# Two row groups and two output groups in one attention unit: the second layer's self and cross attention

## The chip, the cores and the metric

The kernel runs on all eight cores of one Trainium2 chip, each core with two of the sixteen samples; nothing passes between the cores. The metric is the device time in microseconds (us) of the slowest core; less is better.

## The reference, cut to what matters

The model is a decoder of two layers on x of shape (16, 128, 256). Each layer is self attention, cross attention to a context, and an MLP, each added to x after a layer norm. The change lies in the second layer's two attentions:

```python
# self attention "a1": 16 heads of 16, rotary embedding, causal
att = jnp.einsum('bhqd,bhkd->bhqk', rope(q), rope(k)) / sqrt(16)
att = softmax(where(causal, att, -inf), axis=-1)
y   = jnp.einsum('bhqk,bhkd->bhqd', att, v)          # then y @ Wo.T + bo
# cross attention "c1": 32 heads of 8 in 8 groups of 4 heads that share k and v, causal and padding mask
scores = jnp.einsum('bnghd,bmgd->bnghm', q, k) / sqrt(8)
attn   = softmax(where(masks, scores, -inf), axis=-1)
out    = jnp.einsum('bnghm,bmgd->bnghd', attn, v)    # then out @ w_o.T + b_o
```

## The kernel before, in words

The kernel is one program of sections, one after another: the first layer's recurrent attention (to about 593 us of the profiled execution), its cross attention (prefix c0, `layer0_cross`), its MLP, then `causal_attention` called twice, for the second layer's self attention (prefix a1) and cross attention (prefix c1), and last a mixture-of-experts MLP. All data is fp32; a fp32 product is two passes on TensorE, and the profile shows each pass as a record of its own (a transpose is one pass).

`causal_attention` (L1385) keeps queries and keys transposed: 32 channels of one sample lie in one of four row groups (SBUF partitions 32j to 32j+31) of one of two column blocks c. Such 32 channels hold `per_block` heads: two in a1, four in c1. `k_spread` holds the keys once for each head of the block, zero in the other heads' rows, so one product of 32 rows gives the scores of several heads side by side.

The work of a section is cut into **units of four heads**: eight units in a1, sixteen in c1, half of them for each sample. A unit passes through six steps:

1. `scores(u)` on TensorE (L1607 to L1619): in a1 two products of 32 rows by 256 columns, blocks c = 0 and 1 of the same row group j; in c1 one product of 32 rows by 512 columns. They fill one bank of PSUM; three banks take turns, so `scores(u)` waits until unit u-3 has been read.
2. `negate(u)` on VectorE (L1493): four operations (L1499) that scale, mask, move the scores to SBUF and keep the least value.
3. `exp` on ScalarE (L1580), four operations with sums.
4. `turn(u)` on TensorE (L1621): four transposes 128x128 (L1626).
5. `copy_out(u)` on VectorE (L1507): one copy of 128x512 out of PSUM.
6. `weigh(u)` on TensorE (L1629): four value products (L1636), each with weights of 128 rows by 32 columns from `v_pad`, so that its output lies in one of four output groups (PSUM partitions 32j to 32j+31). In a1 and c1 all four of a unit have the same j.

Each engine has its own instruction queue, worked in order; what orders the work is the loop over `step`. TensorE at each step does `scores(step + 2)`, `turn(step)`, `weigh(step - 2)` (L1676 to L1682). When a sample's units are through, `turn_recip(n)` (L1641) transposes the reciprocals of the softmax sums, `divide(n)` on VectorE scales the output, `project_out(n)` (L1650) multiplies with the output weights, and `add_out(n)` (L1522) adds to x. Both samples' reciprocals and output products use bank 0, so `turn_recip(1)` waits for `add_out(0)` (L1645).

The first layer's cross attention c0 is built in the same way, with other shapes. In it `weigh` (L1340) issues two value products into one output group and then two into the next, its scores (L1317) are two products of 32 rows by 256 columns of one pass each in one row group, and its transposes are L1328.

Of the kernel before, what the change touches and what calls it, by code (L numbers as in the profile page):

```python
# [19 lines left out]
ALU = mybir.AluOpType  # L20
# [4 lines left out]
B_ALL, T, D = 16, 128, 256  # L25
B = B_ALL // CORES
N_TOK = B * T
P = 128
KT = D // P
# [1355 lines left out]
def causal_attention(nc, g, prefix, heads, hd, rope, kv_from_ctx, w, t):  # L1385
# [15 lines left out]

    if per_block == 2:
        unit_blocks = [[(0, j), (1, j)] for j in range(4)]
    else:
        unit_blocks = [[(c, j)] for c in range(KT) for j in range(4)]
    per_sample = len(unit_blocks)
    UNITS = [(n, blk) for n in range(B) for blk in unit_blocks]
    NU = len(UNITS)
    Q, K = 0, 1

    def heads_of(blk):
        return [(i * per_block + k, c, j, k) for i, (c, j) in enumerate(blk) for k in range(per_block)]

    with ExitStack() as st:
# [32 lines left out]
        p_av = [g.banks[1], g.banks[5]]  # L1447
        p_recip, p_out = g.banks[0][:, 0:D], g.banks[0][:, D:2 * D]
        p_scores, p_turned = [g.banks[2], g.banks[3], g.banks[4]], [g.banks[6], g.banks[7]]

# [7 lines left out]
        with nc.Block() as block:  # L1458
# [14 lines left out]
            def _(dve):  # L1473
# [19 lines left out]
                def negate(u):  # L1493

                    n, _ = UNITS[u]
                    dve.wait_ge(scored, u + 1)
                    m = mask[:, n, :] if kv_from_ctx else w.causal[:, :]
                    for i in range(unit_heads):
                        ins = dve.tensor_tensor_reduce(probs[:, u % 3, i], p_scores[u % 3][:, i * T:(i + 1) * T], m,  # L1499
                                                       -scale, 3.0e38, ALU.add, ALU.min, low[:, u % 3, i:i + 1])  # L1500
                    ins.then_inc(negated, 1)
# [20 lines left out]
                def add_out(n):  # L1522
                    dve.wait_ge(out_psum, n + 1)
                    dve.tensor_tensor(g.x[:, n, :], g.x[:, n, :], p_out, ALU.add).then_inc(added, 1)

# [32 lines left out]
            def _(act):  # L1558
# [15 lines left out]
                for step in range(NU + 4):  # L1574
                    if step < NU:
                        n, blk = UNITS[step]
                        act.wait_ge(negated, step + 1)
                        for i, c, j, k in heads_of(blk):
                            head = (4 * c + j) * per_block + k
                            ins = act.activation(probs[:, step % 3, i], probs[:, step % 3, i], ACT.Exp, bias=low[:, step % 3, i:i + 1],  # L1580
                                                 scale=-1.0, accum_out=sums[:, n, head:head + 1])
                        ins.then_inc(expd, 1)
                    for n in finish(step - 3):
                        act.wait_ge(recip_turned, n + 1)
                        act.copy(recipT[:, n], p_recip.rearrange("p (c t) -> p c t", c=KT)).then_inc(recipT_done, 1)

            @block.tensor
            def _(pe):
# [18 lines left out]
                def scores(u):  # L1607
                    n, blk = UNITS[u]
# [20 lines left out]
                def weigh(u):  # L1629

                    n, blk = UNITS[u]
# [3 lines left out]
                    for i, c, j, k in heads_of(blk):  # L1635
                        ins = pe.matmul(p_av[n][32 * j:32 * j + 32, c * T:(c + 1) * T],  # L1636
                                        v_pad[:, n, 4 * c + j, 32 * k:32 * k + 32], probsT[:, u % 2, i, :],
                                        start=(k == 0), stop=(k == per_block - 1))
                    ins.then_inc(weighed, 1)

                def turn_recip(n):  # L1641
                    pe.wait_ge(widened, n + 1)
                    if n > 0:

                        pe.wait_ge(added, n)  # L1645
                    for c in range(KT):
                        ins = pe.transpose(p_recip[:, c * T:(c + 1) * T], recip_wide[:, n, c * P:(c + 1) * P], g.ident[:, :])
                    ins.then_inc(recip_turned, 1)

                def project_out(n):  # L1650
                    pe.wait_ge(yT_done, n + 1)
                    o = p_out
                    bias = t["a1_bias_vo"][0:1, D:2 * D] if rope else t["c1_bias_o"][0:1, :]
# [466 lines left out]
```

## Time and profile before

| | us |
|---|---|
| device time, median of 3 runs | 1012.01 |
| device time, lowest and highest | 1010.61, 1022.35 |
| span of the profiled execution, first to last instruction, slowest core (core 3) | 1009.6 |
| spans of the eight cores in it | 998.0 to 1009.6 |
| TensorE busy, share of the span | 743.6 (74%) |
| VectorE, ScalarE, GpSimd busy | 650.7, 298.8, 366.9 |

The page gives no other time of the profiled execution than its span; the span of its slowest core is 2.4 us below the median of the timed runs and 1.0 below the lowest. The profiler's page names each group of instructions by its line, engine and operation, by the buffers it writes and reads (`a_` is a1 here, `c_` is c1 or, on L1317 to L1340, c0), and by its shapes. PE is TensorE's matmul side, PEld its weight loads, DVE VectorE, ACT ScalarE, POOL GpSimd. In a timeline each line gives start and busy time in us, and how many records were merged; a bracket behind it gives the idle time of the engine just before and what ended it. A TensorE record's time contains the run through the array, so the step from one group's start to the next one's is the better measure of what a group costs. PEclk (or "clock") is the clock granted to TensorE: 1.00 is 2.4 GHz and 0.50 is 1.2 GHz.

### The profile page before, as it was taken

What the parts mean: (1) busy time and instruction counts of PE and PEld (TensorE: products, weight loads), DVE (VectorE), ACT (ScalarE), POOL (GpSimd) and SP (SyncE); (2) the same over time, 40 slices, a digit from 0 to 9 for tenths busy, and PEclk for the clock granted to TensorE, in tenths of its full rate; (3) what the DMA queues carried; (4) which work ended last, traced back from release to release, by engine and by line L of the source; (5) the groups of instructions that cost most, each with busy time, mean ns of one, the idle gap of its engine ahead of it and who ended that gap; (6) DMA issues with size and microseconds to landing.
All of it is one profiled execution on the core that took longest, in us unless ns stands there. A gap on an engine that the chain in (4) does not pass through costs nothing. (4 is left out here: it accounts for less than half of the span.)

```text
span 1009.6 us, 11557 instructions; the slowest of 8 cores (998.0 to 1009.6 us)
## 1 busy us (share of the span) xinstructions
PE 743.6 (74%) x3538; PEld 562.3 (56%) x3538; DVE 650.7 (64%) x1744; ACT 298.8 (30%) x836; POOL 366.9 (36%) x497
## 2 busy tenths in 40 slices
PE   5877787236778777767765545999797888938998
PEld 4666565224666665656552234666586554526776
DVE  1999999948788888888886915655312543623222
ACT  2655445411222222222222403534210414501110
POOL 0566656674566556666551632800000010000000
PEclk9978888555555555555555887555698676967999
DMA  4232222042222221222211029000390000000000
GB/s 105 80 86 80 69 69 69 8 140 63 53 51 54 53 53 42 54 52 52 47 31 60 1 58 232 1 1 1 108 330 1 1 1 0 1 20 0 1 1 11
DMA packets 22472, 53.99 MB, mean 53 GB/s; under 512 B 6117, under 2 KB 9703, under 8 KB 21480
## 3 DMA queue, kind: packets, MB, share of 16 engines
q1 hardware_dynamic: 22410, 53.25, 20.1%
q8 instruction: 29, 0.48, 0.2%
q14 instruction: 33, 0.27, 0.1%
HBM read 51.93 MB, written 1.44 MB: 53 GB/s over the span
## 5 line engine op out<-in xcount | busy, mean ns | idle before, releaser
L991 PEld LDWEIGHTS bank<-a_dots,a_pastT 16*128 16x128 f32 (+6 forms) x448 | 102.9, 325 | 15.5 <-issue 11.6
L484 DVE SCALAR_TENSOR_TENSOR a_acc<-a_raw,a_scalars,a_acc 128x256 f32<-128x256 f32 x144 | 108.8, 808 | 1.2
L991 PE MATMUL bank<-a_dots,a_pastT 16*128 16x32 f32 (+6 forms) x448 | 108.7, 393 | 0.0
L930 PE MATMUL bank<-a_xnT,a_wbuf 128*128 128x256 f32 x384 | 97.2, 416 | 2.0 <-ACT a_xnT L816 2.0
L930 PEld LDWEIGHTS bank<-a_xnT,a_wbuf 128*128 128x128 f32 x384 | 81.2, 215 | 15.1 <-ACT a_xnT L816 2.4
L984 PE MATMUL bank<-g_ident,a_past 128*128 128x128 f32 x224 | 57.9, 427 | 26.3 <-ACT a_past L862 26.3
L956 PE MATMUL bank<-g_ident,a_xnT 128*64 128x128 f32 (+1 forms) x64 | 25.3, 448 | 64.5 <-DVE a_xnT L577 64.3
L714 POOL TENSOR_TENSOR a_xnT<-a_xnT,a_raw 128x64 f32<-128x64 f32 (+2 forms) x48 | 21.8, 454 | 111.4 <-PE bank L968 111.4
L984 PEld LDWEIGHTS bank<-g_ident,a_past 128*128 128x128 f32 x224 | 45.3, 228 | 28.9 <-ACT a_past L862 28.3
L968 PE MATMUL bank<-a_acc,a_xn 64*128 64x128 f32 (+1 forms) x128 | 49.7, 499 | 15.0 <-ACT a_xn L853 14.5
L569 DVE TENSOR_TENSOR a_beta<-a_beta 128x48 f32<-128x48 f32 (+2 forms) x192 | 54.6, 284 | 6.6
L562 DVE TENSOR_TENSOR a_beta<-a_wbuf,a_beta 128x48 f32<-128x48 f32 (+2 forms) x192 | 49.6, 259 | 11.4 <-DVE a_beta L554 0.5
L868 ACT COPY a_pastT<-bank 16x512 f32<-16x512 f32 (+6 forms) x56 | 32.5, 580 | 78.5 <-PE bank L984 78.5
L1827 DVE TENSOR_TENSOR e_hidden<-e_gated,bank 128x256 f32<-128x256 f32 x28 | 11.8, 421 | 63.2 <-PE bank L1888 63.1
L853 ACT COPY a_xn<-bank 64x128 f32<-64x128 f32 (+1 forms) x64 | 15.1, 263 | 124.6 <-PE bank L956 124.6
L943 PE MATMUL bank<-a_k,a_kb 128*32 128x32 f32 x256 | 10.5, 231 | 56.3 <-POOL a_kb L677 56.3
L968 PEld LDWEIGHTS bank<-a_acc,a_xn 64*128 64x128 f32 (+1 forms) x128 | 32.1, 311 | 32.2 <-ACT a_xn L853 28.4
L672 POOL TENSOR_TENSOR a_q<-a_acc,a_raw 128x256 f32<-128x256 f32 x16 | 21.0, 1313 | 76.9 <-ACT a_raw L823 76.9
L956 PEld LDWEIGHTS bank<-g_ident,a_xnT 128*64 128x64 f32 (+1 forms) x64 | 8.7, 166 | 71.1 <-DVE a_xnT L577 57.4
L1193 DVE COPY c_probsT<-bank 128x512 f32<-128x512 f32 x32 | 22.1, 692 | 37.4 <-PE bank L1340 36.8
L1291 ACT ACTIVATE w_moe_up<-w_moe_up,c_low 128x256 f32<-128x256 f32 x64 | 32.1, 502 | 42.8 <-DVE c_low L1184 42.8
L943 PEld LDWEIGHTS bank<-a_k,a_kb 128*32 128x32 f32 x256 | 6.5, 125 | 65.4 <-POOL a_kb L677 62.5
(291 smaller groups left out, 1830.8 us busy)
## 6 DMA issues: line engine op xcount, KB each, us to landing
a_rows<-near_groups SPq DMA_DIRECT2D x64, 256.0 KB, 4.6
a_wbuf<-in_a_w SPq DMA_DIRECT2D x16, 641.0 KB, 5.4
w_moe_gate<-in_e_wg SPq DMA_DIRECT2D x1, 3584.0 KB, 15.1
w_moe_up<-in_e_wu SPq DMA_DIRECT2D x1, 3584.0 KB, 25.4
g_moe_down<-in_e_wd SPq DMA_DIRECT2D x1, 3584.0 KB, 33.3
a_sums<-in_m_codes SPq DMA_DIRECT2D x16, 192.0 KB, 3.3
w_moe_gate<-in_m_scales SPq DMA_DIRECT2D x24, 128.0 KB, 7.3
a_dots<-in_a_wo SPq DMA_DIRECT2D x1, 2048.0 KB, 9.4
```

The source lines that it names most:

```text
L484: ins = dve.scalar_tensor_tensor(acc[p][:, c], raw[p][:, c, :, j:j + T], scalar(h, 4 * c + j), acc[p][:, c], ALU.mult, ALU.add)
L562: solving[b].rise(dve.tensor_tensor(step_prod[b][:, i:], wn[:, i:N - 1, 0, i, :], bcast(un[:, i, :], 1, N - 1 - i), ALU.mult))
L569: solving[b].rise(dve.tensor_tensor(un[:, i + 1:], un[:, i + 1:], step_prod[b][:, i:], ALU.subtract))
L714: aged[b].rise(pool.tensor_tensor(old, old, bcast(in_group[b][:, g, 1, N - 1], 1, g * N), ALU.mult))
L868: past_out.rise(act.copy(pastT[0:(m + 1) * CH, q % 2], p_past[q % 2][0:(m + 1) * CH, :] .rearrange("p (h v) -> p h v", h=4)))
L930: ins = pe.matmul(o, lhsT, xnT[:, c, :], start=(c == 0), stop=(c == KT - 1))
L956: ins = pe.transpose(p_group[b][0:rows, k * P:(k + 1) * P], aged_u[:, b].rearrange("p i h -> p (i h)")[:, k * P:k * P + rows], g_ident)
L968: ins = pe.matmul(p_group[b][:, 2 * P:3 * P], aged_uT[0:rows, b, k], spaced[b][0:rows, :, x:x + N], start=(k == 0), stop=(k == len(both) - 1))
L984: ins = pe.transpose(p_past[q % 2][:, i * P:(i + 1) * P], past[:, b, h, :], g.ident[:, :])
L991: ins = pe.matmul(p_y0[:, h * 2 * CH:(h + 1) * 2 * CH], pastT[0:k, q % 2, i, :], dots[0:k, b, h, :, k:k + CH], start=True, stop=True)
L1193: dve.tensor_copy(probsT[:, u % 2], p_turned[u % 2][:, :].rearrange("p (h c t) -> p h c t", h=2, c=2))\
L1291: ins = act.activation(probs[:, step % 3, h], probs[:, step % 3, h], ACT.Exp, bias=low[:, step % 3, h:h + 1], scale=-1.0, accum_out=sums[: ...
```

## The change

A unit still has four heads, and the number of units stays, but its heads are now two from each of two row groups of one column block: row groups 2·pair and 2·pair+1, heads `first` and `first + 1` of each. The scores are two products of 32 rows by 256 columns, one for each row group, and each goes to a bank of its own. Two pairs of banks take turns, so `scores(u)` now waits for unit u-2. The value products run in the order of `heads_of`: output group 2·pair, 2·pair+1, 2·pair, 2·pair+1. The reciprocals and the output product of a sample move to the free half of the bank that holds its outputs, and the wait of `turn_recip(1)` goes. The diff, with index changes on VectorE and ScalarE that alter no operation's size or count left out:

```diff
-    if per_block == 2:
-        unit_blocks = [[(0, j), (1, j)] for j in range(4)]
-    else:
-        unit_blocks = [[(c, j)] for c in range(KT) for j in range(4)]
-    per_sample = len(unit_blocks)
-    UNITS = [(n, blk) for n in range(B) for blk in unit_blocks]
+    unit_heads_of = [(c, pair, first) for c in range(KT) for pair in range(2) for first in range(0, per_block, 2)]
+    per_sample = len(unit_heads_of)
+    UNITS = [(n, *x) for n in range(B) for x in unit_heads_of]
...
-    def heads_of(blk):
-        return [(i * per_block + k, c, j, k) for i, (c, j) in enumerate(blk) for k in range(per_block)]
+    def heads_of(c, pair, first):
+
+        return [(2 * a + i, c, 2 * pair + a, first + i) for i in range(2) for a in range(2)]
...
-        p_recip, p_out = g.banks[0][:, 0:D], g.banks[0][:, D:2 * D]
-        p_scores, p_turned = [g.banks[2], g.banks[3], g.banks[4]], [g.banks[6], g.banks[7]]
+        p_recip = p_out = [p_av[n][:, D:2 * D] for n in range(B)]
+        p_scores, p_turned = [[g.banks[2], g.banks[3]], [g.banks[4], g.banks[0]]], [g.banks[6], g.banks[7]]
...
-                    if u >= 3:
-                        pe.wait_ge(negated, u - 2)
-                    width = BANK // len(blk)
-                    for i, (c, j) in enumerate(blk):
-                        rows = slice(32 * j, 32 * j + 32)
-                        ins = pe.matmul(p_scores[u % 3][:, i * width:(i + 1) * width], qT[rows, c, n * T:(n + 1) * T],
-                                        k_spread[rows, n, c, :, :], start=True, stop=True)
+                    if u >= 2:
+                        pe.wait_ge(negated, u - 1)
+                    for a in range(2):
+                        rows = slice(32 * (2 * pair + a), 32 * (2 * pair + a) + 32)
+                        ins = pe.matmul(p_scores[u % 2][a][:, 0:2 * T], qT[rows, c, n * T:(n + 1) * T],
+                                        k_spread[rows, n, c, first:first + 2, :], start=True, stop=True)
...
-                    if n > 0:
-
-                        pe.wait_ge(added, n)
```

## Rows read from the trace of the kernel before

**Rows 1.** Spans and granted clocks of two of the eight cores

```profile
core 0: 1002.8 us, clock 0.693
...
core 3: 1009.6 us, clock 0.694
```

**Rows 2.** Core 3: windows (start:end length, PE, PEld, DVE, ACT, POOL busy, PEclk, DMA)

```profile
626.90:715.60 88.70, 84.42 (x425) 54.63 (x426) 51.73 (x171) 38.72 (x135) 25.10 (x11) 0.50 0.02 8
715.60:718.90 3.30, 2.39 (x29) 1.56 (x28) 1.83 (x5) 0.00 (x0) 0.00 (x0) 0.99 0.00 0
838.50:859.00 20.50, 18.93 (x53) 9.47 (x54) 8.01 (x52) 11.22 (x56) 0.00 (x0) 0.50 0.00 0
859.00:893.10 34.10, 32.48 (x182) 19.46 (x182) 19.17 (x92) 15.54 (x74) 0.00 (x0) 1.00 0.00 1
860.00:880.00 20.00, 20.00 (x112) 11.80 (x112) 13.18 (x74) 12.06 (x58) 0.00 (x0) 1.00 0.01 1
```

**Rows 3.** Core 3: TensorE timeline, three units of a1 (start, busy us, x records)

```profile
800.35 1.92 PE L1636 MATMUL bank<-a_probsT,a_v_pad 128*32 128x128 f32 x8
802.20 2.07 PE L1617 MATMUL bank<-a_k_spread,a_qT 32*128 32x256 f32 x4
804.20 1.11 PE L1626 MATMUL bank<-g_ident,a_probs 128*128 128x128 f32 x4
805.24 1.92 PE L1636 MATMUL bank<-a_probsT,a_v_pad 128*32 128x128 f32 x8
...
809.06 1.06 PE L1636 MATMUL bank<-a_probsT,a_v_pad 128*32 128x128 f32 x8
810.05 1.13 PE L1617 MATMUL bank<-a_k_spread,a_qT 32*128 32x256 f32 x4
811.11 0.66 PE L1626 MATMUL bank<-g_ident,a_probs 128*128 128x128 f32 x4
811.70 1.06 PE L1636 MATMUL bank<-a_probsT,a_v_pad 128*32 128x128 f32 x8
```

**Rows 4.** Core 3: TensorE timeline, the first layer's cross attention (c0)

```profile
692.64 1.08 PE L1340 MATMUL bank<-c_probsT,w_moe_up 128*32 128x128 f32 x8
693.65 0.79 PE L1317 MATMUL bank<-c_parts 32*128 32x256 f32 x2
...
710.29 0.79 PE L1317 MATMUL bank<-c_parts 32*128 32x256 f32 x2
```

**Rows 5.** Core 3: TensorE timeline, start of a1 and of c1

```profile
789.40 1.15 PE L1617 MATMUL bank<-a_k_spread,a_qT 32*128 32x256 f32 x12 [0.86 <-DVE a_k_spread L1489]
793.21 1.11 PE L1626 MATMUL bank<-g_ident,a_probs 128*128 128x128 f32 x4 [2.66 <-ACT a_probs L1580]
...
836.12 1.13 PE L1617 MATMUL bank<-c_k_spread,c_qT 32*128 32x512 f32 x6 [0.68 <-ACT c_qT L1563]
```

**Rows 6.** Core 3: timeline, end of a1 and of c1

```profile
817.97 1.13 PE L1655 MATMUL bank<-w_a_wo,a_yT 128*128 128x256 f32 x4
...
820.33 0.41 PE L1647 MATMUL bank<-g_ident,a_recip_wide 128*128 128x128 f32 x2 [0.60 <-DVE g_x L1524]
...
824.99 0.42 DVE L1524 TENSOR_TENSOR g_x<-g_x,bank 128x256 f32<-128x256 f32 x1 [3.31 <-PE bank L1656]
...
884.61 0.66 PE L1626 MATMUL bank<-g_ident,c_probs 128*128 128x128 f32 x4
...
892.90 0.42 DVE L1524 TENSOR_TENSOR g_x<-g_x,bank 128x256 f32<-128x256 f32 x1 [1.85 <-PE bank L1656]
```

**Rows 7.** Core 0: timeline, first score group and last addition of a1 and of c1

```profile
785.02 1.15 PE L1617 MATMUL bank<-a_k_spread,a_qT 32*128 32x256 f32 x12 [0.86 <-DVE a_k_spread L1489]
...
823.93 0.42 DVE L1524 TENSOR_TENSOR g_x<-g_x,bank 128x256 f32<-128x256 f32 x1 [1.85 <-PE bank L1656]
...
835.19 1.13 PE L1617 MATMUL bank<-c_k_spread,c_qT 32*128 32x512 f32 x6 [0.68 <-ACT c_qT L1563]
...
887.34 0.42 DVE L1524 TENSOR_TENSOR g_x<-g_x,bank 128x256 f32<-128x256 f32 x1 [1.85 <-PE bank L1656]
```

More of the change, by code:

```diff
@@ L1493, in negate @@
                 def negate(u):
-                    n, _ = UNITS[u]
+                    n = UNITS[u][0]
                     dve.wait_ge(scored, u + 1)
@@ L1498, in negate @@
                     for i in range(unit_heads):
-                        ins = dve.tensor_tensor_reduce(probs[:, u % 3, i], p_scores[u % 3][:, i * T:(i + 1) * T], m,
+                        ins = dve.tensor_tensor_reduce(probs[:, u % 3, i], p_scores[u % 2][i // 2][:, i % 2 * T:(i % 2 + 1) * T], m,
                                                        -scale, 3.0e38, ALU.add, ALU.min, low[:, u % 3, i:i + 1])
@@ L1523, in add_out @@
                     dve.wait_ge(out_psum, n + 1)
-                    dve.tensor_tensor(g.x[:, n, :], g.x[:, n, :], p_out, ALU.add).then_inc(added, 1)
+                    dve.tensor_tensor(g.x[:, n, :], g.x[:, n, :], p_out[n], ALU.add).then_inc(added, 1)
                 norm.statistics(dve)
@@ L1575, in _ @@
                     if step < NU:
-                        n, blk = UNITS[step]
+                        n, *x = UNITS[step]
                         act.wait_ge(negated, step + 1)
-                        for i, c, j, k in heads_of(blk):
+                        for i, c, j, k in heads_of(*x):
                             head = (4 * c + j) * per_block + k
@@ L1584, in _ @@
                         act.wait_ge(recip_turned, n + 1)
-                        act.copy(recipT[:, n], p_recip.rearrange("p (c t) -> p c t", c=KT)).then_inc(recipT_done, 1)
+                        act.copy(recipT[:, n], p_recip[n].rearrange("p (c t) -> p c t", c=KT)).then_inc(recipT_done, 1)
             @block.tensor
@@ L1607, in scores @@
                 def scores(u):
-                    n, blk = UNITS[u]
+                    n, c, pair, first = UNITS[u]
                     if u == 0:
@@ L1629, in weigh @@
                 def weigh(u):
-                    n, blk = UNITS[u]
+                    n, *x = UNITS[u]
                     if u == 0:
@@ L1634, in weigh @@
                     pe.wait_ge(turned_out, u + 1)
-                    for i, c, j, k in heads_of(blk):
+                    for i, c, j, k in heads_of(*x):
                         ins = pe.matmul(p_av[n][32 * j:32 * j + 32, c * T:(c + 1) * T],
@@ L1642, in turn_recip @@
                     pe.wait_ge(widened, n + 1)
[L1643 to L1645 removed]
                     for c in range(KT):
[L1647 removed]
+                        ins = pe.transpose(p_recip[n][:, c * T:(c + 1) * T], recip_wide[:, n, c * P:(c + 1) * P], g.ident[:, :])
                     ins.then_inc(recip_turned, 1)
@@ L1651, in project_out @@
                     pe.wait_ge(yT_done, n + 1)
-                    o = p_out
+                    o = p_out[n]
                     bias = t["a1_bias_vo"][0:1, D:2 * D] if rope else t["c1_bias_o"][0:1, :]
```

## The prediction, made before the changed kernel was run

> **What bounds the kernel now.** I read the spans of the cores first: core 3 ends last at 1009.6 us, core 0 is a typical one at 1002.8 [rows 1]. The sections follow one another, so what a1 and c1 take stands on the path whole. On core 3 a1 runs from its first scores at 789.40 to its last addition at 825.41, 36.0 us [rows 5, 6], and c1 from 836.12 to 893.32, 57.2 us. On core 0 they take 39.3 and 52.6 us [rows 7]. Together that is 93.2 and 91.9 us of some 1010.
>
> The windows say who bounds in there, and that it depends on TensorE's clock. In c1 from 860 to 880 us TensorE is busy 20.00 us of 20, VectorE 13.18, ScalarE 12.06 [rows 2]. The clock was at 0.50 from 838.5 to 859 and at 1.00 afterwards; nothing else about the units differs.
>
> The timeline prices a unit. At the low clock one takes 4.89 us (800.35 to 805.24): value products 1.85, scores 2.00, transposes 1.04. At the full clock it takes 2.64 (809.06 to 811.70): 0.99, 1.06, 0.59 [rows 3]. The groups stand close together, with no wait for another engine between them, so a unit costs what TensorE takes for it. c1's units stream the same: two passes of 512 columns instead of four of 256, and the first group of three units takes 1.13 us in c1 against 1.15 in a1 [rows 5].
>
> **The change part by part.** *Scores.* The counts of columns stay in a1 (four passes of 256) and in c1 (two of 512 become four of 256), but two passes now lie in one row group and two in another. That row groups run side by side the trace of before shows at the start of a1: there three units in three row groups are issued at once, and their 12 records take 1.15 us, as long as the 4 records of one unit later, 1.13, at the same full clock [rows 3, 5]. So the new group costs what two passes cost one after another. At the low clock half the columns take what all of them take at the full one, 1.06, and a little more for what does not shrink with the clock; I take 1.1 instead of 2.00. Bounds: 1.06, and 2.00 if nothing overlaps. The 32 more matmul records of c1 and their weight loads fall under the other row group's stream.
>
> *Value products.* Eight passes now alternate between two output groups. c0 does the same with two groups, and its 8 records take from 692.64 to 693.65, 1.01 us at the low clock [rows 4], against 1.85 in a1 for the same shape. I take 1.01; bounds 0.99 (half of the columns, by the full-clock row) and 1.85.
>
> *Transposes* stay: 1.04. So a unit at the low clock falls from 4.89 to 1.04 + 1.1 + 1.01 = 3.15 us. VectorE and ScalarE need 13.18 and 12.06 us in 20 us or 7.6 units, 1.73 and 1.59 for one, and stay hidden.
>
> *The new wait.* `scores(u)` needs `negate(u-2)` instead of u-3. Behind it in TensorE's queue stand `turn(u-2)` and `weigh(u-4)`. At 3.15 us a unit, 6.3 us lie between the starts of the scores u-2 and u; the former take 1.1 and their negation about 1 (four reads, within VectorE's 1.73), so 4 us are left. At the full clock about 2 are left. Only `scores(2)` used to be issued at once and must now wait for `negate(0)`; that falls into the 2.66 us in which TensorE idles before the first transposes [rows 5]. Cost nothing. Instead the first unit's scores are two passes deep and not four, half of 1.15 less the run through the array: 0.4 us earlier, in both sections. The change of banks moves no other operation; one wait goes in a1: `turn_recip(1)` idled 0.60 us for `add_out(0)` [rows 6]. In c1 that addition was long done.
>
> *The clock.* This decides the sum. Will the changed units get the full clock, as those of before did after a while? The nearest rows are c0's: the same transposes, value products that overlap in two output groups, short scores of 32 rows. There TensorE was busy 84.42 us of 88.70, and the clock was 0.50 throughout. It came back at 715.6 [rows 2], 4.5 us after the last scores (710.29 + 0.79, [rows 4]), when transposes and value products alone were left. The units of before, with no overlap, got it while scores still ran. The changed unit is c0's in kind, so I choose: low until some 4 us after the last scores of each section, then full. The slowest core counts, and one core that stays low is enough.
>
> The Trainium skill says (TensorE: Matmul & The Clock Gate, Part 4) that transposes do not count as busy in the way other matmuls do. Their share of a unit rises here, from 1.04 of 4.89 to 1.04 of 3.15; the rule thus also speaks for the low clock, and no row separates it from the overlap.
>
> **The sum, for core 3.** a1: start to first transposes 3.81, now 3.4. Six transposes groups, five scores, four value groups at the low clock: 6.24 + 5.5 + 4.04 = 15.8. Then, still low, transposes, values, the reciprocal's two transposes (about 0.5), transposes, values: 4.6. Two last value groups at the full clock, the second behind its copy: 1.3. From the first output product to the end 7.44 before [rows 6]; less 0.6 for the wait, less 1.2 because the second output product then fell to the low clock, which by this timing it escapes: 5.6. Sum 30.7 instead of 36.0.
>
> c1: 3.4; 14 transposes groups, 13 scores, 12 value groups and a reciprocal: 14.56 + 14.3 + 12.1 + 0.5 = 41.5. The output product of the first sample, 1.76 at the full clock (817.97 to 819.73, the idle time before 820.33), mostly low: 2.6. From 884.61 to the end 8.7 before [rows 6], all at the full clock, less half of four value groups, 4 × 0.44: 6.9. Sum 54.4 instead of 57.2.
>
> So core 3 gains 5.3 + 2.8 = 8.1 us. Core 0 gains 8.6 in a1 and loses 1.8 in c1, where it had the full clock after 10 us: 6.8. The units get shorter by a third at the low clock, but lose the full one: 24 units give back little. The slowest core goes from 1009.6 to 1001.5, and the time, 2.4 above the span as the median of the runs is, to **1004 us**. Its own range: ±1.5 for the scores' 1.1, ±2 for the moment at which the clock returns, ±3 for where c1's projections and the last MLP meet the clock and for which core ends last: 998 to 1010.
>
> **Rivals.**
>
> *A: the clock rises as before.* For it: c1's units of before did get it, at 859, and the changed ones keep TensorE as busy. Against it: c0. A unit at the full clock would be 0.59 + 0.6 + 0.55 = 1.74, level with VectorE's 1.73; I take 1.8. With c1 low for three units only, as on core 0: 3.4 + 6.3 + 11 × 1.8 + 0.3 + 1.76 + 6.9 = 38.5, or 18.7 us less than before on core 3 and 14.1 on core 0. With a1 as in the sum: 989 us. The rule of the Trainium skill that TensorE kept busy without gaps gets its full clock (TensorE: Matmul & The Clock Gate, "Why this matters for your kernels") would bring this out; c0's 95% busy at 0.50 speaks against the rule.
>
> *B: the clock stays low to the end of c1.* The tails, output products and projections then run low too. a1: 3.4 + 15.8 + 4.6 + 2.0 + 3.5 + 5.1 = 34.4. c1: 3.4 + 41.5 + 3.5 + 6.1 + 5.6 = 60.1. Together 94.5 against 93.2 and 91.9, and up to 3 for the projections between them: about 4 slower, 1016 us. It decides the sign as soon as the clock fails to return in either section's end. Against it: c0's end, where it did.
>
> *C: only one of the two halves overlaps.* The value products of both groups read the same rows, the scores the same shapes; if one half stays serial, a low unit is 4.0 us. c1: 54.4 + 12 × 0.84 = 64.5; a1: 30.7 + 5 = 35.7; in all 7 to 8 slower, 1020. If neither overlaps, the units are those of before: 1012. Against both: [rows 4, 5].
>
> **How the numbers follow.** The forecast has a chance of 0.70, A 0.12, B 0.10, C 0.08. The range reaches from the lower side of the forecast's own, a little into A (cores that regain the clock late in c1), to B: 996 to 1016. A measurement of this kernel tells some 2% from no change, 20 us: below 992 only most of A, 0.08; above 1032 only a worse C with the low tails of B, 0.02; the rest, 0.90, is within.
>
> **What would show it.** Right: in the units of a1 and c1 the clock is 0.50 until after the last scores; a unit is near 3.15 us; scores x4 take about 1.1 and values x8 about 1.0 from start to start; a1 takes 31 us and c1 54 on every core, so that the cores' spans differ less in c1. Wrong: a granted clock of 1.00 among the units (A), a low clock in the output products (B), value products still 1.85 us from start to start at the low clock (C), or VectorE's copies becoming what TensorE waits for.

## The result and the profile after

| | before | after |
|---|---|---|
| device time, median of 21 runs each | 1009.82 us | 1006.85 us |
| ratio, with its 95% interval | | 0.9953 [0.9934, 0.9973] |
| span of the profiled execution, slowest core | 1009.6 (core 3) | 1002.8 (core 7) |
| TensorE, VectorE busy | 743.6, 650.7 | 742.9, 649.9 |
| a1, first scores to last addition, on the eight cores | 36.0 to 39.3 | 29.5 to 30.4 |
| c1, the same | 52.6 (core 3: 57.2) | 58.2 to 59.3 |

Some executions of either kernel run in a slower state, in which the cores of one die show a lower granted clock: the medians here and below include them, the ratios and intervals leave them out, and where a profiled execution was one (e2_values_overlap_only) only the cores of the other die are given.

By the ratio the kernel gets about 4.7 us faster, 0.5%: clear of noise, and within the 2% that was called no change. It is the difference of two large moves. a1 gets 8.9 to 9.9 us shorter on five cores and 5.6 to 6.6 on cores 3, 4 and 5; c1 gets 5.6 to 6.7 longer on seven cores and 2.0 on core 3. On the five cores a1 had been at the low clock in the kernel before as well, from 1.5 us after its first scores to 4.1 or 4.2 after its last; core 0 of before (columns as in [rows 2]):

```profile
786.50:813.80 27.30, 24.98 (x82) 16.06 (x83) 11.54 (x70) 12.96 (x64) 0.00 (x0) 0.50 0.00 1
```

So there the change had no full clock to lose in a1, and its shorter units came through whole. The spans and granted clocks of two cores after:

```profile
core 0: 1002.4 us, clock 0.674
...
core 7: 1002.8 us, clock 0.677
```

Beside [rows 1], the mean clock has fallen, on core 0 from 0.693 to 0.674. On core 0 the span hardly moves, because the sections ahead of a1 ended 2.9 us later in this execution; a1 −8.9, what lies between −0.7, c1 +6.6, the rest −0.2 make the other side of that sum. Section lengths are therefore the better evidence for the two sections, and the timed ratio the only one for the whole. From a1's first scores to c1's last addition the cores took 99.8 to 103.9 us before and 98.3 to 99.8 after: 3.0 to 4.4 less on six cores, 1.5 less on core 4, and the same on core 5.

Windows of core 7 after (columns as in [rows 2]), the low stretches of a1 and c1, what follows the second, and a piece from the middle of c1:

```profile
787.71:808.19 20.48, 19.78 (x94) 11.29 (x95) 11.41 (x67) 12.97 (x64) 0.00 (x0) 0.50 0.01 2
828.67:879.86 51.19, 50.73 (x248) 28.36 (x248) 25.50 (x139) 26.37 (x129) 0.00 (x0) 0.50 0.00 1
879.87:883.28 3.41, 1.58 (x16) 1.04 (x13) 1.67 (x4) 0.37 (x1) 0.00 (x0) 1.00 0.00 0
840.00:870.00 30.00, 30.00 (x152) 16.78 (x150) 15.92 (x85) 15.68 (x77) 0.00 (x0) 0.50 0.00 1
```

The last row answers to the last of [rows 2]: TensorE still fills every microsecond, VectorE and ScalarE have half the time free, but the clock is 0.50 where it had been 1.00. On all eight cores the clock falls 1.8 to 2.3 us after c1's first scores and stays low until all of its scores are through. The Trainium skill's rule that TensorE kept busy without a gap gets the full clock (TensorE: Matmul & The Clock Gate, "Why this matters for your kernels") is contradicted here: 30.00 busy microseconds of 30.00, and the clock was 0.50.

TensorE timeline of core 7 after, start and one unit of a1, one unit of c1:

```profile
786.23 0.71 PE L1614 MATMUL bank<-a_k_spread,a_qT 32*128 32x256 f32 x8 [0.86 <-DVE a_k_spread L1487]
787.96 1.22 PE L1614 MATMUL bank<-a_k_spread,a_qT 32*128 32x256 f32 x4 [1.01 <-DVE a_low L1497]
789.64 1.12 PE L1623 MATMUL bank<-g_ident,a_probs 128*128 128x128 f32 x4 [0.46 <-ACT a_probs L1578]
...
796.08 1.22 PE L1614 MATMUL bank<-a_k_spread,a_qT 32*128 32x256 f32 x4
797.24 1.12 PE L1623 MATMUL bank<-g_ident,a_probs 128*128 128x128 f32 x4
798.28 1.07 PE L1633 MATMUL bank<-a_probsT,a_v_pad 128*32 128x128 f32 x8
799.28 1.22 PE L1614 MATMUL bank<-a_k_spread,a_qT 32*128 32x256 f32 x4
...
846.38 1.22 PE L1614 MATMUL bank<-c_k_spread,c_qT 32*128 32x256 f32 x4
847.53 1.12 PE L1623 MATMUL bank<-g_ident,c_probs 128*128 128x128 f32 x4
848.58 1.07 PE L1633 MATMUL bank<-c_probsT,c_v_pad 128*32 128x128 f32 x8
```

Read the steps from start to start: 796.08, 797.24, 798.28, 799.28 give scores 1.16, transposes 1.04, values 1.00, a unit of 3.20 us against 4.89 [rows 3], in both sections. The overlap is real: scores 2.00 → 1.16, value products 1.85 → 1.00. The Trainium skill's account of array packing, by which small products in different row or column groups run at the same time (TensorE: Matmul & The Clock Gate, Part 3), agrees with these two pairs. But 3.20 is above the 2.64 of the old unit at the full clock, which c1 had for most of its length. The first rows show the new wait: the third unit's scores stand at 787.96, 1.01 us idle behind a negation, within what was idle anyway, as 786.23 to 789.64 is 3.41 against 3.81 [rows 5].

The end of c1, same view:

```profile
869.39 1.22 PE L1614 MATMUL bank<-c_k_spread,c_qT 32*128 32x256 f32 x4
870.55 1.12 PE L1623 MATMUL bank<-g_ident,c_probs 128*128 128x128 f32 x4
871.60 1.07 PE L1633 MATMUL bank<-c_probsT,c_v_pad 128*32 128x128 f32 x8
872.60 2.08 PE L1649 MATMUL bank<-w_c_wo,c_yT 128*128 128x256 f32 x4
874.60 1.22 PE L1650 MATMUL bank<-w_c_bias_o,g_ones 1*128 1x256 f32 x2
875.75 1.11 PE L1623 MATMUL bank<-g_ident,c_probs 128*128 128x128 f32 x4
...
877.79 1.12 PE L1623 MATMUL bank<-g_ident,c_probs 128*128 128x128 f32 x4
878.84 1.10 PE L1633 MATMUL bank<-c_probsT,c_v_pad 128*32 128x128 f32 x16
880.77 0.63 PE L1633 MATMUL bank<-c_probsT,c_v_pad 128*32 128x128 f32 x8 [0.83 <-DVE c_probsT L1505]
...
882.78 1.62 PE L1649 MATMUL bank<-w_c_wo,c_yT 128*128 128x256 f32 x4 [0.99 <-DVE c_yT L1517]
```

The last scores end at 870.6; transposes still take 1.04 from start to start at 875.75 and 877.79, and only at 879.87 does the clock rise: 9.3 us after the last scores, not 4. On the eight cores it is 9.2 to 9.6. And at 883.28 the clock falls again, in the middle of the second sample's output product, which therefore takes 1.62 us; on core 4, where it falls only after that product, the product takes 1.13.

### The profile page after: what moved, and what is told of

Read it like the earlier page. It is cut to its first block and busy times, and to the rows that moved or that the text cites. A ratio compares the mean times of both kernels' runs of the same rounds, so it can differ in the third digit from the quotient of the medians.

```text
span 1002.8 us, 11619 instructions; the slowest of 8 cores (993.0 to 1002.8 us)
## 1 busy us (share of the span) xinstructions
PE 742.9 (74%) x3570; PEld 558.3 (56%) x3570; DVE 649.9 (65%) x1744; ACT 298.4 (30%) x836; POOL 365.4 (36%) x497
## 5 line engine op out<-in xcount | busy, mean ns | idle before, releaser
L956 PE MATMUL bank<-g_ident,a_xnT 128*64 128x128 f32 (+1 forms) x64 | 25.3, 448 | 63.8 <-DVE a_xnT L577 63.7
L968 PE MATMUL bank<-a_acc,a_xn 64*128 64x128 f32 (+1 forms) x128 | 49.7, 499 | 15.0 <-ACT a_xn L853 14.5
L943 PE MATMUL bank<-a_k,a_kb 128*32 128x32 f32 x256 | 10.5, 230 | 57.7 <-POOL a_kb L677 57.7
L1291 ACT ACTIVATE w_moe_up<-w_moe_up,c_low 128x256 f32<-128x256 f32 x64 | 31.9, 499 | 41.6 <-DVE c_low L1184 41.6
```

The lines of the kernel that those rows point to most:

```text
L956: ins = pe.transpose(p_group[b][0:rows, k * P:(k + 1) * P], aged_u[:, b].rearrange("p i h -> p (i h)")[:, k * P:k * P + rows], g_ident)
L968: ins = pe.matmul(p_group[b][:, 2 * P:3 * P], aged_uT[0:rows, b, k], spaced[b][0:rows, :, x:x + N], start=(k == 0), stop=(k == len(both) - 1))
L1291: ins = act.activation(probs[:, step % 3, h], probs[:, step % 3, h], ACT.Exp, bias=low[:, step % 3, h:h + 1], scale=-1.0, accum_out=sums[: ...
```

## The experiments

All ratios are to the kernel before, which had medians of 1009.0 to 1010.1 us in these comparisons. a1 and c1 are their lengths over the eight cores in the profiled execution (e2_values_overlap_only: cores 4 to 7). A difference between two of the kernels is taken from their ratios.

| kernel | median us | ratio | a1 | c1 |
|---|---|---|---|---|
| e1_scores_overlap_only | 1001.05 | 0.9920 [0.9891, 0.9949] | 30.1–33.0 | 48.6–50.5 |
| e2_values_overlap_only | 1028.29 | 1.0180 [1.0140, 1.0221] | 35.8–35.9 | 72.5–73.4 |
| before_128_rows | 998.49 | 0.9896 [0.9862, 0.9930] | 28.3–28.7 | 46.5–47.5 |
| after_128_rows | 987.88 | 0.9782 [0.9755, 0.9809] | 24.0–25.3 | 40.1–41.1 |
| a1_only | 1007.77 | 0.9986 [0.9963, 1.0008] | 29.8–30.4 | 51.6, 57.1 |
| after_64_rows | 1024.57 | 1.0149 [1.0116, 1.0182] | 33.5–35.5 | 67.6–68.8 |
| after_128_rows_late | 987.20 | 0.9788 [0.9765, 0.9811] | 23.6–25.1 | 40.1–41.6 |
| c0_too_128_rows | 961.45 | 0.9510 [0.9473, 0.9547] | 24.0–25.4 | 40.1–41.1 |
| c1_without_output_bias | 1002.07 | 0.9913 [0.9887, 0.9940] | 29.8–30.4 | 53.9–55.5 |
| wait_put_back | 1009.22 (one run) | | 31.6 | 55.8–56.5 |

**One overlap at a time.** First the change with its value products split: those of the first output group ahead of the transposes, those of the second behind, so that two groups never stand side by side.

```diff
-                    for i, c, j, k in heads_of(*x):
+                    for i, c, j, k in heads_of(*x)[a::2]:
...
                     if step + 2 < NU:
                         scores(step + 2)
+                    if 2 <= step < NU + 2:
+                        weigh(step - 2, 0)
                     if step < NU:
                         turn(step)
                     if 2 <= step < NU + 2:
-                        weigh(step - 2)
+                        weigh(step - 2, 1)
```

> Only the scores overlap here: the value products of one output group are issued ahead of the unit's four transposes and those of the other behind them, so that they cannot run side by side. A low-clock unit should then be 1.16 (scores) + 1.0 + 1.04 + 1.0 = 4.2 us, one at the full clock about 2.3. Theory V (the overlap of the value products is what keeps the clock at 0.50): the clock returns among the units, after 10 to 20 us, as in the kernel before; a1 30 to 35 us, c1 50 to 55, in all 2 to 10 us less than before. Rival theory T (the share of the transposes in a unit keeps it low): 1.04 of 4.2 is more than the 1.04 of 4.89 of before, so it returns late or never; never would be a1 38 and c1 70. Rival theory P (chance of phase): no difference in the clock from the changed kernel beyond a few us.

Its windows and units on core 0:

```profile
834.90:851.90 17.00, 16.17 (x62) 9.19 (x64) 7.51 (x45) 10.45 (x53) 0.00 (x0) 0.50 0.00 0
851.97:880.00 28.03, 27.02 (x194) 16.61 (x192) 17.63 (x90) 15.37 (x74) 0.00 (x0) 1.00 0.01 1
```

```profile
838.98 1.22 PE L1614 MATMUL bank<-c_k_spread,c_qT 32*128 32x256 f32 x4
840.13 1.06 PE L1633 MATMUL bank<-c_probsT,c_v_pad 128*32 128x128 f32 x4
841.12 1.12 PE L1623 MATMUL bank<-g_ident,c_probs 128*128 128x128 f32 x4
842.17 1.06 PE L1633 MATMUL bank<-c_probsT,c_v_pad 128*32 128x128 f32 x4
843.16 1.23 PE L1614 MATMUL bank<-c_k_spread,c_qT 32*128 32x256 f32 x4
...
861.03 0.70 PE L1614 MATMUL bank<-c_k_spread,c_qT 32*128 32x256 f32 x4
...
863.35 0.70 PE L1614 MATMUL bank<-c_k_spread,c_qT 32*128 32x256 f32 x4
```

At the low clock this unit is dearer, 4.18 us, but the clock comes back in the middle of c1, and then it costs 2.32. So c1 is some 10 us shorter than with both overlaps. The ratio, 0.9920, lies ahead of the change's 0.9953, but their intervals overlap; the lengths of c1 tell the two apart, the times do not.

The mirror case splits the scores (first row group ahead of the transposes, second behind) and keeps the value products together:

```diff
-                    for a in range(2):
+                    for a in parts:
...
                     if step + 2 < NU:
-                        scores(step + 2)
+                        scores(step + 2, (0,))
                     if step < NU:
                         turn(step)
+                    if step + 2 < NU:
+                        scores(step + 2, (1,))
```

> Only the value products overlap here: the score product of one row group is issued ahead of the transposes, that of the other behind them. A low-clock unit should be 1.15 + 1.04 + 1.15 + 1.0 = 4.35 us. Theory V and theory R (scores of 32 rows, two passes at a time, count for little in keeping the clock up): the clock stays at 0.50 until the scores are through; a1 about 37 us, c1 about 73, in all 18 us slower than before. Rival theory T (share of transposes): 1.04 of 4.35, nearly the same as in the kernel with only the scores overlapping, so both should have the same clock.

One window over nearly all of its c1 on core 4:

```profile
832.00:896.00 64.00, 62.33 (x230) 33.09 (x231) 25.17 (x141) 26.52 (x129) 0.00 (x0) 0.51 0.00 1
```

The clock stays low nearly to the end, and each unit takes 4.34 us (850.74 to 855.08): 1.8% slower than before. Serial scores of 32 rows do not bring the clock back beside overlapped value products. Taken with the first experiment: with scores of 32 rows the clock is lost with the overlap of the value products, and the overlap of the scores is the half that pays.

The pair also bears on the transposes, whose part the prediction left open. At the low clock they are 1.04 of 4.18 us in the first unit and 1.04 of 4.34 in the second, a quarter of both, yet one kernel regains the clock among its units and the other does not. The prediction weighed the Trainium skill's statement that transposes do not count as busy in the same way as other products (TensorE: Matmul & The Clock Gate, Part 4); their share does not tell these two kernels apart, and the first ran them at the full clock, at 0.59 of 2.32 us.

**Scores over 128 rows.** A product of 32 rows costs as much as one of 128: at the full clock the four score passes of a unit step by 1.06 us with 32 rows [rows 3] and by 0.97 with 128 (rows below). So the queries are copied four times, each copy with one row group filled and zeros elsewhere, and the scores read all rows; the sums are the same.

```diff
+        q_rows = s.sb("q_rows", [P, 4, KT, N_TOK])
...
+                pool.memset(q_rows[:, :, :, :], 0.0).then_inc(q_zero, 1)
...
+                for j in range(4):
+                    rows = slice(32 * j, 32 * j + 32)
+                    q = qT[rows] if rope else p_qk[Q][0][rows, :].rearrange("p (c t) -> p c t", c=KT)
+                    act.copy(q_rows[rows, j], q).then_inc(q_apart, 1)
...
-                        ins = pe.matmul(p_scores[u % 2][a][:, 0:2 * T], qT[rows, c, n * T:(n + 1) * T],
-                                        k_spread[rows, n, c, first:first + 2, :], start=True, stop=True)
+                        ins = pe.matmul(p_scores[u % 2][a][:, 0:2 * T], q_rows[:, 2 * pair + a, c, n * T:(n + 1) * T],
+                                        k_spread[:, n, c, first:first + 2, :], start=True, stop=True)
```

First on the kernel before, then on the changed one (shown):

> The kernel before, with one thing altered: the queries lie in four copies, one for each row group, with zeros in the other rows, and a score product takes all 128 rows instead of 32. Columns, passes, units, banks and the value products in one output group stay, so a unit should still be 4.9 us low and 2.6 full; the four copies cost some 1 us at the start of c1 and nothing in a1, where ScalarE does them while VectorE prepares the keys. Theory R (the few rows of the scores keep the clock low): the clock returns within about 7 us of the start of the units in both sections, a1 about 30 us and c1 about 51 instead of 39 and 53: 8 to 11 us less in all. Theories V and T (overlap of the value products; share of the transposes): the clock as in the kernel before, and the time the same or 1 to 3 us more, since the first three units no longer run side by side.

> The changed kernel with score products of 128 rows (queries in four copies with zeros in the other rows). The scores no longer overlap, 2.0 us a low-clock unit, the value products still do, 1.0; a unit is 2.0 + 1.04 + 1.0 = 4.05 us low and 1.06 + 0.59 + 0.55 = 2.2 full. Theory R: the clock returns within 7 us of the start of the units; a1 about 26 us and c1 about 45, 20 us less than before in all (ratio 0.98). Theories V and T: the clock stays at 0.50 until the scores are through, and every unit is 0.85 us longer than in the changed kernel: a1 about 35, c1 about 70, 13 us slower than before.

Windows of both kernels on core 0, a1 and c1 (before_128_rows first), and units of the second:

```profile
786.50:811.70 25.20, 22.21 (x139) 16.73 (x140) 14.84 (x79) 14.71 (x67) 0.00 (x0) 1.00 0.01 1
826.60:870.00 43.40, 41.72 (x234) 26.16 (x234) 27.54 (x150) 28.37 (x135) 0.00 (x0) 1.00 0.00 1
```

```profile
785.20:807.10 21.90, 19.11 (x139) 13.09 (x139) 14.91 (x79) 14.65 (x67) 0.00 (x0) 1.00 0.01 1
822.80:862.90 40.10, 37.25 (x272) 26.57 (x272) 28.38 (x152) 28.21 (x134) 0.00 (x0) 1.00 0.01 1
```

```profile
841.27 1.13 PE L1620 MATMUL bank<-c_k_spread,c_q_rows 128*128 128x256 f32 x4
842.24 0.60 PE L1629 MATMUL bank<-g_ident,c_probs 128*128 128x128 f32 x4
842.77 0.63 PE L1639 MATMUL bank<-c_probsT,c_v_pad 128*32 128x128 f32 x8
843.33 1.13 PE L1620 MATMUL bank<-c_k_spread,c_q_rows 128*128 128x256 f32 x4
```

On this core the clock is 1.00 through the units of both sections: theory R had expected it back within 7 us, and it is not lost at all. It is not so everywhere: on cores 1, 2, 4, 5 and 6 of the second kernel c1 starts at 0.50 and has the clock back 3.3 to 3.4 us later. The scores are serial again, 0.97 us, yet a unit takes 2.06. And here the overlapped value products, 0.56 instead of 0.99, are gain: 24 units of 0.43 are 10.3 us, the two ratios lie 0.0114 or 11.5 us apart, and their intervals do not meet. The very part of the change that went with the lost clock is worth having once the scores keep it. The copies are not free: between the end of a1 and the start of c1 lie 12.3 to 14.5 us, against 10.1 to 10.5 in the changed kernel.

**Rows or serial scores?** The same kernel, scores over the 64 rows of the pair:

```diff
+                        rows = slice(64 * pair, 64 * pair + 64)
-                        ins = pe.matmul(p_scores[u % 2][a][:, 0:2 * T], q_rows[:, 2 * pair + a, c, n * T:(n + 1) * T],
-                                        k_spread[:, n, c, first:first + 2, :], start=True, stop=True)
+                        ins = pe.matmul(p_scores[u % 2][a][:, 0:2 * T], q_rows[rows, 2 * pair + a, c, n * T:(n + 1) * T],
+                                        k_spread[rows, n, c, first:first + 2, :], start=True, stop=True)
```

> As the kernel with scores of 128 rows, but each score product takes the 64 rows of its pair of row groups. Nothing overlaps in the scores (both use the same 64 rows), so passes, columns, order and every duration are those of the 128-row kernel: a unit of 4.05 us at the low clock. Theory R (rows count): 64 are too few beside overlapping value products, the clock stays at 0.50 until the scores are through, a1 about 34 us, c1 about 71, in all 13 us slower than before (ratio 1.013). Rival theory O (what cost the changed kernel its clock was that the scores overlapped, and any serial scores bring it back): the clock returns as with 128 rows, ratio 0.98.

```profile
834.80:892.80 58.00, 58.00 (x217) 34.76 (x215) 25.42 (x145) 26.81 (x131) 0.00 (x0) 0.50 0.00 1
```

That window of core 0 is the plainest of the study: TensorE busy 58.00 of 58.00 us, clock 0.50. Same instructions in number, order and columns as in after_128_rows, only the rows differ, and c1 goes from 40–41 to 68–69 us. Beside overlapped value products it is the rows that decide. They do not do so alone: c1 of the kernel before had scores of 32 rows, its value products in one group, and got the full clock after a while [rows 2].

**Can the clock be regained?** With the first two units of a section on 32 rows and the others on 128:

```diff
+                        rows = slice(32 * (2 * pair + a), 32 * (2 * pair + a) + 32) if u < 2 else slice(0, P)
```

> The kernel with scores of 128 rows, but the first two units of each section take 32 rows, as in the changed kernel. In the 128-row kernel the clock was never lost ahead of the units; here it should be, as in the changed one. Theory R: it comes back within about 7 us of the third unit's scores; a1 26 to 28 us, c1 43 to 45, 4 to 6 us more than with 128 rows throughout (ratio 0.983 to 0.985). Rival theory E (the whole gain of 128 rows is that the clock is held on entering, and once lost it would stay lost): a1 about 34, c1 about 70, ratio 1.01.

Windows of core 0 in c1:

```profile
822.70:830.10 7.40, 6.99 (x23) 5.24 (x24) 3.59 (x28) 6.52 (x28) 0.00 (x0) 0.50 0.00 0
830.17:864.29 34.12, 32.09 (x251) 23.13 (x249) 24.68 (x125) 21.88 (x106) 0.00 (x0) 1.00 0.01 1
```

The clock was low as c1 began and came back within 7.5 us, among the 128-row units. a1 of this core never lost it; on cores 4, 5 and 7 it fell 1.4 to 1.5 us after a1's first scores and was back 3.4 us later. So it can be regained, as theory R has it. The 4 to 6 us that this was expected to cost did not come: the ratio is that of after_128_rows.

**The change in a1 alone**, c1 left as before (the old function beside the new one):

```diff
 def layer1_cross(nc, g, w):
-    causal_attention(nc, g, "c1", 32, 8, False, True, w, w.cross1)
+    causal_attention_one_group(nc, g, "c1", 32, 8, False, True, w, w.cross1)
```

> The change in the self attention a1 alone; the cross attention c1 runs the function as it was before. My reading of the two traces: in a1 the shorter low-clock units gain more than the full clock would have given back in so short a section, and in c1 they do not. a1 30.4 us, c1 as before at 52.6 on most cores (57 on a core with bad luck): 8 to 9 us less than before, ratio 0.991, better than the changed kernel by 4 us or more. Rival: c1's own loss is an artefact of how a1 ends, and c1 here takes 56 or more on most cores; then the ratio is no better than the changed kernel's 0.995.

This missed: 0.991 was expected, and 0.9986 can't be told from no change. a1 gained what it should, but the unchanged c1 took 57.1 us on six cores and 51.6 on two, against 52.6 before. Windows of c1 on core 0, then on core 3:

```profile
832.95:853.42 20.47, 18.75 (x52) 9.31 (x52) 8.17 (x52) 11.32 (x56) 0.00 (x0) 0.50 0.00 0
853.43:887.50 34.07, 32.60 (x183) 19.57 (x182) 19.03 (x92) 15.48 (x74) 0.00 (x0) 1.00 0.00 1
...
829.80:835.10 5.30, 2.49 (x12) 1.00 (x12) 3.30 (x25) 3.56 (x18) 0.00 (x0) 1.00 0.00 0
835.11:841.93 6.82, 6.82 (x20) 3.60 (x20) 2.81 (x19) 4.83 (x26) 0.00 (x0) 0.50 0.00 0
841.94:881.00 39.06, 37.61 (x210) 22.34 (x209) 22.02 (x110) 18.77 (x90) 0.00 (x0) 1.00 0.00 1
```

The same instructions were at the low clock for 20.5 us on one core and for 6.8 on another. The first is what core 3 had in the kernel before [rows 2]. How long the old c1 stays low goes, on all sixteen cores of the two traces, with how soon after its first scores the clock falls. Where it fell after 2.2 to 2.4 us (six cores here, core 3 of before) it stayed low for 20.5; after 2.5 to 2.6 (the other seven of before), for 10.2; after 5.3 (two here), for 6.8. So what runs ahead of c1 can have a price in c1, and here it gave about half of a1's gain back. Why a few tenths of a microsecond decide this is not shown.

**Why was the clock late at c1's end?** Two kernels. (The expectation of the first names 7.7 us for core 4 of the changed kernel. It was 9.6: the last scores of that core end at 863.1, and its clock rises at 872.7.) The first leaves the addition of c1's output bias out (two passes of one row for each sample):

```diff
-                        pe.matmul(o, yT[:, n, c, :], t[f"{prefix}_wo"][:, c, :], start=(c == 0), stop=False)
-                    pe.matmul(o, g.ones[0:1, 0:T], bias, start=False, stop=True).then_inc(out_psum, 1)
+                        ins = pe.matmul(o, yT[:, n, c, :], t[f"{prefix}_wo"][:, c, :], start=(c == 0), stop=(c == KT - 1 and not rope))
+                    if rope:
+                        ins = pe.matmul(o, g.ones[0:1, 0:T], bias, start=False, stop=True)
+                    ins.then_inc(out_psum, 1)
```

> The changed kernel without the product that adds the output bias in c1 (ones of one row by the bias, two passes of one row for each sample); so it leaves the addition of the output bias of the second cross attention out. In the changed kernel those two passes took 1.1 us for the first sample at the low clock, and the clock came back 9.3 us after the last scores on core 7, 7.7 on core 4. Theory N (these one-row passes count as little work for TensorE and hold the clock down, so the return comes late because of them): c1 falls from 58.2 to 59.3 us to about 55.5, the passes' own 1.1 and about 1 us at the end, and in addition some 2 us because the first sample's end and the last value products get the full clock; the clock is back 5 to 7 us after the last scores. Rival P (the time of return depends on something else, for one where the units' end happens to fall): c1 falls by the passes' own price alone, to 56.5 to 57.5, and the clock is back 7.5 us or more after the last scores. Ratio to the kernel before 0.9915 by N, 0.9935 by P.

The other puts the dropped wait back:

```diff
                 def turn_recip(n):
                     pe.wait_ge(widened, n + 1)
+                    if n > 0:
+                        pe.wait_ge(added, n)
```

> The changed kernel with the one wait put back that the change drops: the transposes of the second sample's reciprocals wait again for the addition of the first sample's output. The prediction priced this wait at 0.6 us of a1 and at nothing in c1. Theory (the wait had a price only because the first output product stood right ahead of it): a1 gets 0.3 to 0.8 us longer than in the changed kernel, which had 29.5 to 30.4 us on its cores, and those two transposes show idle time ended by VectorE's addition; c1 stays at 58.2 to 59.3. Rival (at the low clock the second sample's sums are ready so late that the addition has long been done): a1 stays within 0.2 us and the transposes show no such idle time. The time of the whole can't tell them apart; the records do.

Without the bias passes c1 takes 55.5 us on seven cores, the number of theory N. On core 0 the clock is back at 876.02, 6.2 us after the last scores ended at 869.85. Alone that would look like proof. But with the wait put back, and the bias passes in place, c1 is 55.8 to 56.5. The low stretch of c1 on core 0, first without the bias passes, then with the wait:

```profile
828.24:876.01 47.77, 47.01 (x228) 26.51 (x225) 24.62 (x137) 26.04 (x129) 0.00 (x0) 0.50 0.00 1
...
834.95:879.32 44.37, 43.84 (x210) 24.71 (x210) 23.23 (x127) 25.26 (x124) 0.00 (x0) 0.50 0.00 1
```

TensorE on core 0 with the wait, in a1 and at the end of c1:

```profile
816.04 0.41 PE L1643 MATMUL bank<-g_ident,a_recip_wide 128*128 128x128 f32 x2 [0.60 <-DVE g_x L1522]
817.44 1.68 PE L1651 MATMUL bank<-w_a_wo,a_yT 128*128 128x256 f32 x4 [0.99 <-DVE a_yT L1517]
...
874.54 1.22 PE L1614 MATMUL bank<-c_k_spread,c_qT 32*128 32x256 f32 x4
...
880.19 0.66 PE L1623 MATMUL bank<-g_ident,c_probs 128*128 128x128 f32 x4
```

Here the clock rose at 879.32, 3.6 us after the last scores ended at 875.76, and the transposes at 880.19 are fast. c1's code is that of the changed kernel, and what differs ahead of it is a1's end. Over the eight cores one and the same c1 gets the clock back 9.2 to 9.6 us after its last scores in the changed kernel and 3.0 to 3.9 with the wait, and it is 2 to 3 us shorter by that. At its start the clock falls 1.8 to 2.3 us after the first scores in the changed kernel and 2.5 to 3.4 after with the wait.

The moment of that fall also gives a fairer look at theory N. Cores 1, 4 and 6 of the changed kernel lost the clock 2.20 to 2.25 us after c1's first scores and had it back 9.6 after the last. Seven cores without the bias passes lost it after 2.15 to 2.23 and had it back after 6.1 to 6.2 (the eighth: 2.27 and 2.8). So for like starts, leaving the passes out goes with a return 3.4 us earlier. Whether that is because such passes count for little, as theory N says, or because all that stands behind them moves up by their 1.15 us, these runs do not separate, and what fixes the moment of the return stays open. What they show is that it moves, and by how much.

The expectation for the wait missed in both of its numbers. Its rows are as the theory said, 0.60 of idle time ended by VectorE's addition. But a1 is 31.6 us on every core, 1.2 longer than the longest after and 2.1 longer than the shortest, where 0.3 to 0.8 was expected: the second sample's output product comes later and so falls partly to the low clock, 1.68 instead of 1.13. And c1 did not stay at 58.2 to 59.3. The two together took 88.1 us on core 0, against 89.6 without the wait; but the stretch between them grew by 1.0, so that from a1's first scores to c1's last addition it is 99.3 against 99.8.

**The version that beats both.** The same zero-padded queries for c0 as well (its `q_rows` made on ScalarE, some tiles moved to make room), on top of after_128_rows:

```diff
-                        ins = pe.matmul(p_scores[u % 3][:, h * S:(h + 1) * S], parts[rows, n, Q, j, tt * P:(tt + 1) * P],
-                                        parts[rows, n, K, j, :], start=True, stop=True)
+                        ins = pe.matmul(p_scores[u % 3][:, h * S:(h + 1) * S], q_rows[:, group, j, tt * P:(tt + 1) * P],
+                                        parts[:, n, K, j, :], start=True, stop=True)
```

> The kernel with scores of 128 rows in a1 and c1, and the same in the first layer's cross attention c0, whose clock was 0.50 for 88.7 us in the kernel before; the queries' parts are copied to four zero-padded tiles by ScalarE (some 4 us ahead of the first scores at worst), and three tiles lie in other places to make room. Theory R: the clock returns among c0's 32 units; with a unit at some 1.8 us instead of 2.77 the section is 20 to 28 us shorter, ratio to before 0.95 to 0.96. Rival theory F (scores of one fp32r pass are too short to matter whatever their rows): the clock stays at 0.50 there, and the ratio is 0.98, as with a1 and c1 alone, or a few us worse for the copies.

Window of core 0, the greater part of c0:

```profile
652.60:693.40 40.80, 35.86 (x346) 25.52 (x340) 33.61 (x118) 28.00 (x94) 0.00 (x0) 1.00 0.01 2
```

c0 had been at 0.50 for 88.70 us [rows 2]; here most of it is at 1.00, and the kernel takes 4.9% less than before, by the two ratios 27 us less than after_128_rows. That was theory R's number.

## Why the prediction was right or wrong

- *The sign, and that it can't be told from no change at 2%*: right. 1004 us was forecast, 1006.85 measured. The gain was put at 6.8 (core 0) to 8.1 us (core 3); the ratio says 4.7, between 2.7 and 6.7, so the gain was overestimated. Part of the nearness is luck: the forecast counted 8 us down from a median of three runs, 1012.01, and 21 runs gave 1009.82.
- *The unit at the low clock*: 3.15 forecast, 3.20 measured. Scores 1.1 against 1.16, values 1.01 against 1.00, transposes 1.04 as priced. Rival C, that one half stays serial, is out.
- *The low clock through all units* of both sections, on every core: right but for the first 2 us or so (0.50 from 828.67 to 879.86 on core 7). It came from the likeness with c0, and c0_too_128_rows and after_64_rows now bear that likeness out. Rival A is out for this kernel; of its size after_128_rows gives an idea, where the units do have the clock: 987.88 us, near the 989 of A. One premise was too wide: "the units of before got it while scores still ran" holds for c1 on every core and for a1 on cores 3, 4 and 5, not for a1 on the other five. For a1 the sum did not need it.
- *The new wait costs nothing and the start gets 0.4 shorter*: right, 3.81 to 3.41.
- *a1 30.7*: right, 29.5 to 30.4. The clock rose 4.5 us after the last scores of core 7 there (803.70 to 808.19), as assumed, and the second output product escaped the low clock, 1.13 us. The prediction had that escape (1.2) and the dropped wait (0.6) as two terms; wait_put_back shows that they hang together, since with the wait the product is late and runs partly low: 0.60 and 0.55 on core 0.
- *c1 54.4*: **this step failed**, by 4.8 us on core 7 (59.2) and by 3.8 to 4.9 on the eight. The mis-sized term is "low until some 4 us after the last scores of each section, then full": in c1 it was 9.2 to 9.6 us, and on core 7 the clock then fell again after 3.4 us. By its parts on core 7: units 42.3 (830.33 to 872.60) against 41.5, the first output product with its bias 3.15 against 2.6, and from 875.75 to the last addition's end at 886.01 10.3 against 6.9. The 3.4 in the last one are value products, transposes and the second output product at the clock that the prediction had called full. This is half of rival B, whose 60.1 for c1 was nearer than the forecast's 54.4; in a1 B was wrong.
- The error came from taking one row, c0's end, for a constant. wait_put_back shows 3.0 to 3.9 us for the same c1 behind another end of a1. The range of ±2 that the text gave for this moment was too narrow. Why the return was late in c1 is not fully known; leaving out the bias passes went with 3.4 us of it.
- Why the whole still came within 3 us: in a1 the forecast was up to 1.2 too high, the slowest core of before had a c1 of 57.2, so that on that core c1 lost only 2.0, and the three runs counted from were high, as said above.
- The theory for a1_only, that the old c1 would stay as it was, fell too: 57.1 us on six cores against 52.6.

## What to carry to other kernels

Price a unit of matmuls at the clock that the new unit will get, not at the one the old unit had: here an overlap took a third off the unit (4.89 to 3.20 us), and the old unit at the full clock was still cheaper (2.64). Where operands use few rows, try padding them with zeros to 128 before packing them side by side; here that kept the clock for the price of four copies, and turned a change worth 0.5% into one worth 2.2%, and 4.9% with c0. And look at the sections behind the one that gets shorter: unchanged code moved by 5 us.

## What the runs showed of the hardware

- Beside value products in two output groups, rows decide where busy time does not: 58.00 of 58.00 us busy at 0.50 with scores of 64 rows, 1.00 for 40.10 us with 37.25 busy and scores of 128 rows, all else equal.
- Zero rows count: in the 128-row kernels three quarters of the rows that the scores read in the queries are zeros, and the clock stays.
- The return of the clock after the last 32-row scores is no constant. For one and the same c1 it was 9.2 to 9.6 us in the changed kernel and 3.0 to 3.9 with the wait put back; in the changed a1 it was 3.4 to 5.2.
- Two 32-row products in different row groups cost 1.16 us where two in one cost 2.00, and value products in two output groups 1.00 where one group took 1.85, all at the low clock. At the full clock the value products took 0.56 instead of 0.99.
